# One layer on one core: the recurrence pairs moved from a stage of their own into the second half of attention, with the batch taken in parts of 8, 4 and 4 tiles

### Which function is being tuned?

```python
x = x + attn(layernorm(x))        # q, k, v; rmsnorm and rope; 50*tanh(scores/50); causal softmax; @ wo.T
x = x + wkv(w, u, layernorm(x), ctx)
x = x + ffn(layernorm(x))         # shared expert + top 6 of 16 routed experts

def wkv(w, u, k, v):              # per channel, over the 128 tokens of a tile
    no = maximum(o, u + kt)
    A, Ex = exp(o - no), exp(u + kt - no)
    y = (A * p + Ex * vt) / (A * q + Ex)
    no2 = maximum(w + o, kt)
    A2, E2 = exp(w + o - no2), exp(kt - no2)
    p, q, o = A2 * p + E2 * vt, A2 * q + E2, no2
```

### Which lines change?

1. The order of attention: the 8 first tiles go through all 8 head groups (64 steps), then tiles 8 to 11, then 12 to 15 (32 steps each).
2. Weights are fetched and split once, in 8 pieces of double width for each group, during the first 64 steps, and both parts are stored to `w_split` in memory. In the last 64 steps, where a group lasts 4 steps, they are loaded from there.
3. The stage of the recurrence is gone. A pair's recurrence is cut into 11 slots; one slot goes with each of the last 64 attention steps, and two slots go with each of the first 20 shared-expert steps. VectorE's part of a slot stands at the end of its attention step, behind the lower half of the probabilities. All transposes and logits of a slot use one bank, `R_`; to free it, the attention output and the transposed q and k share `QY_`.
4. VectorE's reciprocal of 1024 columns becomes Ln and Exp on ScalarE and one refining step in multiplications; some subtractions move to GpSimd.
5. All 32 shared-expert steps now follow attention in the pipelined form; the routing comes at step 20. Two scatter rounds instead of three come ahead of the routed experts' weights.

The diff at its core:

```diff
-    xg = nc.dram_tensor("xg", (NSTEP_B * P, DW), F32, kind="Internal").ap()
-    yg = nc.dram_tensor("yg", (NSTEP_B * P, D), F32, kind="Internal").ap()
+    w_split = nc.dram_tensor("w_split", (NG, 2, P, WCOLS), F32, kind="Internal").ap()
+    xg = nc.dram_tensor("xg", (NBLK * P, DW), F32, kind="Internal").ap()
+    xn_rows = nc.dram_tensor("xn_rows", (10, P, DW), F32, kind="Internal").ap()
+    yg = nc.dram_tensor("yg", (NBLK * P, D), F32, kind="Internal").ap()
...
-        def attention(eng, step):
...
-            for i in range(4):
-                step(i, i % 2, i, 0, 0, 0, True, i > 0, i > 1, i > 2)
-            def group(base, gp, last):
-                with eng.Fori(4, B - 1, 2) as b:
-                    s = eng.snap(base + b)
-                    step(s, 0, b, base, gp, gp, True, True, True, True)
-                    step(s + 1, 1, b + 1, base, gp, gp, True, True, True, True)
-                for i in range(3 if last else 4):
-                    step(base + B + i, i % 2, i, base + B, 1 - gp, gp if i < 3 else 1 - gp,
-                         not last, not last or i < 1, not last or i < 2, True)
-            with eng.Fori(0, NSTEP_B - 4 * B + 1, 2 * B) as base:
-                group(base, 0, False)
-                group(base + B, 1, False)
...
-        def mixed_pairs(eng, step):
...
-            step(-1, True, False, False, False, False, False)
-            step(0, True, True, False, False, False, False)
-            step(1, True, True, True, False, False, False)
-            step(2, True, True, True, True, True, False)
-            for q in range(3, NQ - 1):
-                step(q, True, True, True, True, True, True)
-            step(NQ - 1, False, True, True, True, True, True)
-            step(NQ, False, False, True, True, False, True)
-            step(NQ + 1, False, False, False, True, False, False)
...
+        SPLIT = NSTEP_B // 2
+        PITCH = 11
...
+        def pieces_of(s):
+            if not isinstance(s, int) or s < SPLIT - HB:
+                return [s + HB]
+            return {NSTEP_B - 4: [SHARED_AT, SHARED_AT + 1], NSTEP_B - 3: [SHARED_AT + 2, SHARED_AT + 3],
+                    NSTEP_B - 2: [SHARED_AT + 4], NSTEP_B - 1: [SHARED_AT + 5]}.get(s, [])
...
+        def place_of(s):
+            if s < SPLIT:
+                return (s // HB) % 2, s % HB, (s // HB) % NG
+            i = s - SPLIT
+            return (i // 4) % 2, HB + 4 * (i // 32) + i % 4, (i // 4) % NG
...
+        def rec_pe(pe, w, at):
+            p, r = w // PITCH, w % PITCH
+            q, k = p, p - 1
+            front, back, far = p < NQ, 0 <= k < NQ, 0 <= k - 1 < NQ
+            if at == "end" and r == 1 and front:
+                pe.wait_ge(ln_done, 2 * call_front(q) + 1)
+                if far:
+                    pe.wait_ge(loW, 2 * k)
...
+        def rec_dve(dve, w):
+            p, r = w // PITCH, w % PITCH
+            q, k = p, p - 1
+            front, back, far = 0 <= p < NQ, 0 <= k < NQ, 0 <= k - 1 < NQ
+            if (r, back) == (9, True) or (r, far) == (0, True):
+                j, of = (0, k) if r == 9 else (1, k - 1)
+                dve.wait_ge(hiW, 2 * of + j + 1)
+                dve.tensor_tensor(stage[:, j, 1, :], R_[:, :], stage[:, j, 0, :].bitcast(F32),
+                                  ALU.subtract).then_inc(loW, 1)
+            if r == 0 and back:
+                dve.wait_ge(inv_done, k + 1)
+                dve.tensor_tensor(qS[:, :, 0:T], qS[:, :, 0:T], e2[:, :, 1:T + 1], ALU.mult).then_inc(rec_done, 1)
+            if r == 1 and back:
+                dve.wait_ge(two_done, k + 1)
+                dve.wait_ge(first_done, k + 1)
+                dve.tensor_tensor(pS[:, :, 0:T], pS[:, :, 0:T], qS[:, :, 0:T], ALU.mult).then_inc(y_done, 1)
+            if r == 5 and front:
+                dve.wait_ge(a2_done, KC * q + KC)
+                dve.wait_ge(e2_done, q + 1)
+                dve.tensor_tensor_scan(flat(qS), flat(a2), flat(e2), 0.0, ALU.mult, ALU.add).then_inc(qscan, 1)
...
+            if r == 2:
+                dve.wait_ge(kT_in, 2 * q + 2)
+                dve.tensor_tensor_scan(flat(oS), flat(wrst), flat(kS), NEG, ALU.add, ALU.max).then_inc(o_scan, 1)
+            if r in (7, 8):
+                half = slice((r - 7) * KC * (T + 1), (r - 6) * KC * (T + 1))
+                dve.wait_ge(e2v_done, q + 1)
+                dve.tensor_tensor_scan(flat(pS)[:, half], flat(a2)[:, half], flat(e2v)[:, half], 0.0,
+                                       ALU.mult, ALU.add).then_inc(pscan, 1)
+            if r == 8:
+                dve.wait_ge(aA_done, q + 1)
...
+                dve.wait_ge(dE_done, q + 1)
+                dve.wait_ge(qm_done, q + 1)
+                dve.tensor_tensor(qS[:, :, 0:T], qS[:, :, 0:T], dE[:, :, :], ALU.add).then_inc(den_done, 1)
...
+        def attention(eng, step):
+            for s in range(B):
+                step(s, s % 2, *place_of(s))
+            with eng.Fori(1, NG // 2 - 1) as i:
+                for j in range(B):
+                    s = eng.snap(i * B + j)
+                    step(s, j % 2, j // HB, j % HB, i * 2 + j // HB)
+            for s in range(SPLIT - B, NSTEP_B):
+                step(s, s % 2, *place_of(s))
+            for s in range(NSTEP_B, NSTEP_B + 3):
+                step(s, s % 2, 0, 0, 0)
...
+        NAB = 12
+        def shared_of(t):
+            if t < 2 * NAB:
+                return t // NAB, t % NAB
+            return (t - 2 * NAB) // (B - NAB), NAB + t % (B - NAB)
+        def rec_slots(t):
+            return [SPLIT + 2 * t, SPLIT + 2 * t + 1] if t < ROUTE_AT else [None] * 2
...
+                        at = bass.ds(b * PIECE, PIECE)
+                        wait(sp, split_st, 32 * s)
+                        sp.dma_start(xg[bass.ds(s * P, P), :], blank).then_inc(xg_zero, 16)
+                        for h in range(2):
+                            sp.dma_start(w_split[bass.ds(g, 1), h, :, at].rearrange("o p c -> (o p) c"),
+                                         w_hl[h][:, fw, at].bitcast(F32)).then_inc(split_st, 16)
...
+                    if isinstance(s, int) and s >= SPLIT - 4:
+                        i = s - SPLIT
+                        if s == SPLIT:
+                            sp.wait_ge(split_st, 32 * SPLIT)
+                        if i + 4 < 64:
+                            sp_group(i)
+                    if rec:
+                        rec_sp(sp, s - SPLIT)
+                def sp_group(i):
+                    r = i % 4
+                    n = i // 4 + 1
+                    for c in {0: (), 1: (0, 1), 2: (2,), 3: (3,)}[r]:
+                        at = slice(c * D * 2, (c + 1) * D * 2)
+                        if c == 3:
+                            sp.wait_ge(wo_done, SPLIT + 4 * (n - 1))
+                        for h in range(2):
+                            sp.dma_start(w_hl[h][:, n % 2, at].bitcast(F32), w_split[n % NG, h, :, at])\
+                                .then_inc(group_in[n % 2], 16)
...
+                    if back:
+                        pe.wait_ge(p_hi, s - 1)
...
+                    if rec:
+                        rec_pe(pe, s - SPLIT, "mid")
+                    if tail:
+                        pe.wait_ge(oT_hi, s - 2)
...
+                    if rec:
+                        rec_pe(pe, s - SPLIT, "end")
...
+                        hook(slots[0])
                     if back:
...
+                        dve.wait_ge(p_hi, s)
+                        dve.tensor_tensor(pT[:, 1, :, :], heads(ex), pT[:, 0, :, :].bitcast(F32),
+                                          ALU.subtract).then_inc(p_lo, 1)
+                    if rec:
+                        rec_dve(dve, s - SPLIT)
```

More of the change, by code:

```diff
@@ L31 @@
 NG = NH // HG
+HB = B // 2
 IP = 384
@@ new lines, in build @@
+        w_ready, w_hi_pool = sem("w_ready"), sem("w_hi_pool")
+        scattered = [sem(f"scattered{i}") for i in range(4)]
+        x_in, y_st = [sem("x_in0"), sem("x_in1")], [sem("y_st0"), sem("y_st1")]
+        trS, xs_hi, xs_lo, y_out = sem("trS"), sem("xs_hi"), sem("xs_lo"), sem("y_out")
+        g_in = [sem(f"g_in{b}") for b in range(B)]
+        rounds = sem("rounds")
+        cc_done, zeroed, hold_done, stored_by = sem("cc_done"), sem("zeroed"), sem("hold_done"), sem("stored_by")
+        ring = [flat(t)[:, 0:PIECE] for t in (kS, oS, e2v, wrst)]
@@ new lines, in build @@
+        ring_in = [sem(f"ring_in{i}") for i in range(len(ring))]
+        counts = R_
+        xin = [flat(qS)[:, 0:DW], flat(pS)[:, 0:DW]]
+        ysb = [flat(a2)[:, 0:D], flat(e2)[:, 0:D]]
+        GATE, UP, HT_, YS, YF, TX_ = bank[0:2], bank[2:4], bank[4], bank[6:8], bank[5:7], bank[7]
+        SHARED_AT = NG * HB
+        NZERO = NBLK
+        FIRST_AT = SHARED_AT + 2 * HB
+        SPLIT = NSTEP_B // 2
+        PITCH = 11
+        NLATE = 5
+        cj = lambda t, j: t[:, :, :].rearrange("p (c j) t -> p j c t", j=2)[:, j, :, :]
@@ new lines, in place_of, with call_front, call_back, rows_of @@
+        def place_of(s):
```

(244 more changed lines are left out.)

980 lines of the change are left out of this document (393 added, 587 removed).

### What does the profiler show before the change?

The page is one execution under the profiler, slowest core; times in us unless marked ns, Lnnn a source line. Parts: engine busy times, 40 slices in busy tenths (PEclk is TensorE's granted clock), DMA queues, the critical chain, the costliest instruction groups (busy, mean ns, idle before and its releaser), DMA issues. The chain is left out here.

```text
span 2347.7 us, 43901 instructions
## 1 busy us (share of the span) xinstructions
PE 2071.4 (88%) x12188; PEld 1856.1 (79%) x12189; DVE 1191.5 (51%) x2390; ACT 897.8 (38%) x2127; POOL 1002.7 (43%) x1130
## 2 busy tenths in 40 slices
PE   3999999999999999962566686988899999999997
PEld 3888888888888888852555575877799999988887
DVE  5555555555555555559999754322233333333332
ACT  5545445454545454542333211222233333333332
POOL 3333333333333333334545335056442342287874
PEclk9999999999999999985676788999899999999999
DMA  8444444444444444411221245355453353388897
GB/s 311 168 162 164 152 154 163 160 151 157 163 154 153 163 163 152 155 50 42 67 99 50 76 172 207 109 170 180 162 153 120 116 156 116 120 193 197 189 201 198
DMA packets 182578, 351.46 MB, mean 150 GB/s; under 512 B 19456, under 2 KB 72960, under 8 KB 182528
## 3 DMA queue, kind: packets, MB, share of 16 engines
q1 hardware_dynamic: 129056, 240.60, 31.0%
q0 software_dynamic: 21504, 51.13, 9.4%
q10 hardware_dynamic: 31968, 59.12, 7.7%
HBM read 206.60 MB, written 144.18 MB: 149 GB/s over the span
## 5 line engine op out<-in xcount | busy, mean ns | idle before, releaser
L1216 PE MATMUL bank<-w_hi,xT 128*128 x1776 | 481.2, 333 | 19.6 <-issue 17.5
L411 PE MATMUL bank<-w_hi,xT 128*128 128x512 f32 x1024 | 349.9, 403 | 5.3 <-DMA xT<-xT_att 5.3
L1216 PEld LDWEIGHTS bank<-w_hi,xT 128*128 128x128 f32 x1776 | 320.2, 191 | 40.6 <-issue 37.5
L675 DVE TENSOR_TENSOR hT<-bank,hT 128x384 fp32r<-128x384 f32 x143 | 79.6, 556 | 453.1 <-ACT hT L672 405.4
L584 POOL TENSOR_TENSOR rr<-rr,expo 128x4 f32<-128x4 f32 x128 | 128.9, 1007 | 391.1 <-DVE rr L524 391.1
L1216 PE MATMUL bank<-w_lo,xT 128*128 x888 | 289.4, 326 | 0.0
L1226 PE MATMUL bank<-w_hi,hT 128*128 x666 | 232.2, 403 | 16.8 <-issue 11.7
L411 PEld LDWEIGHTS bank<-w_hi,xT 128*128 128x128 f32 x1024 | 193.9, 189 | 46.3 <-issue 5.7
L453 PE MATMUL bank<-w_hi,xT 128*128 128x256 f32 x1024 | 209.3, 287 | 0.0
L672 ACT ACTIVATE hT<-bank 128x384 fp32r<-128x384 f32 x143 | 70.2, 491 | 356.3 <-PE bank L665 311.9
L411 PE MATMUL bank<-w_lo,xT 128*128 128x512 f32 x512 | 202.6, 396 | 0.0
(11 more groups left out here) (217 smaller groups left out, 4731.2 us busy)
## 6 DMA issues: line engine op xcount, KB each, us to landing
xT<-xT_att SPq DMA_DIRECT2D x128, 512.0 KB, 3.5
xg<-aA SPq DMA_DIRECT2D x128, 264.0 KB, 3.6
yg<-aA SPq DMA_DIRECT2D x128, 256.0 KB, 3.8
raw<-in_weights SPq DMA_DIRECT2D x176, 136.0 KB
xT<-xT_ffn SPq DMA_DIRECT2D x32, 512.0 KB
qS<-xg ACTq DMA_DIRECT2D x56, 264.0 KB
pS<-xg ACTq DMA_DIRECT2D x55, 264.0 KB
yg<-a ACTq DMA_DIRECT2D x56, 256.0 KB
```

The costliest lines, as they stand in the source:

```text
L411: last = pe.matmul(bank[par][:, :], xT[:, par, a, c * P:(c + 1) * P], w_hl[w][:, fw, c * 512:(c + 1) * 512], start=n == 0, stop=n == 11)
L675: dve.tensor_tensor(hT[:, 1, :], src[:, 0:IP], hT[:, 0, :].bitcast(F32), ALU.subtract).then_inc(hT_lo, 1)
L1216: last = pe.matmul(out_[:, 0:I], xT[:, par, a, c * P:(c + 1) * P], flat(w_hl[w])[:, bass.ds(at + (c * 2 * I + half_ * I), I)], start=n == ...
```

### What were the times without the change?

| what | value |
|---|---|
| time, median of 3 (lowest to highest) | 2341.51 us (2337.05 to 2346.87) |
| the profiled execution: time, span | 2349.5 us, 2347.7 us |
| busy: PE, PEld, DVE, ACT, POOL | 2071.4, 1856.1, 1191.5, 897.8, 1002.7 us |
| mean granted TensorE clock | 0.937 |
| DMA moved | 351.46 MB, 150 GB/s |

### What did the forecast say?

TensorE was taken to bound attention, VectorE the recurrence stage. From 2341 us, 252 us of TensorE work replace 492, gaining 240; less 65 of waits, traffic and scatter leaves 175, rounded to 2165 us, range 2115 to 2235.

### Faster or slower?

Run time went down by 3.2%.

The changed kernel took 2270.99 us (median of 8 runs, 2265.48 to 2274.42) against 2346.24 us (8 runs) of the kernel before: ratio 0.9681, interval 0.9663 to 0.9700, 75 us or 3.2% faster. The forecast was 2165 us with a range of 2115 to 2235; the direction was right, the gain is less than half of it.

The account below looks back on a forecast made before the run.

Parts of the forecast that it names:

- TensorE bounds attention, at full clock: Attention before the change: TensorE busy 971 of 975 us, 7.6 us for each of 128 steps, at full clock.
- That traffic: First half of attention: 278 KB of piece and 557 KB of stores instead of 136 KB, perhaps 5 us.
- 32 shared steps at 6.3 us, 202 us, plus 30 us of waits in the first 20: Shared experts: a routed block's 6.8 us less row transposes, 32 steps; two slots a step cost 1.5 us on 20.
- not full either: The 174 us of shared experts behind the recurrence stage, taken as not filled by TensorE's work before the change.
- VectorE keeps up at 0.4 us a step, 25 us: Attention steps with slots: VectorE fits under 8.1 us, but uneven slots make TensorE wait 0.4 us a step, 25 us.
- 2.1 us a slot: VectorE's load from the recurrence: 180 us over 88 slots, beside 4.3 us a step in attention.
- TensorE's work for the slots, 36 us in attention: Recurrence's transposes and logits on TensorE: some 6 us a pair, together 50 us over attention and shared steps.
- The extra scatter round, 5 us: Routed experts: an extra scatter among the expert weights costs 5 us.
- The way named for a slower end: VectorE's in-order queue adds each slot's 2.1 us and waits, 4 us on 64 steps; shared steps 10 us: 2431 us.

### Why the forecast had the direction right and the gain too large

The main cause of the outcome: the recurrence, which, before, had a stage of 318 us in which TensorE was busy 168 us at a clock of 0.66, now runs beside attention. With the first 65 slots taken out of attention and run alone, they took 200.7 us; inside it they lengthen the last 64 steps by 87 us (590 against 503 us). Hiding them is worth that difference of 114 us, and the whole showed it: 2389.5 us with the slots alone, 2271.0 with them hidden. It is more than the whole gain: with the slots alone the kernel is 1.9% slower than the kernel before, 2389.5 against 2344.2 us, though that one too had work beside its recurrence, 12 of the shared steps. Stage by stage in the two profiles, recurrence and shared experts fell from 492 to 292 us; of these 200 us the second half of attention took back 93, the first half 12 and the routed experts 17.

**TensorE bounds attention, at full clock: right.** An ordinary step without a slot took 7.6 us, also where more memory traffic ran beside it (252 GB/s instead of 156). That traffic was priced at 5 us. The first 64 steps took 493 instead of 482 us: 6.4 us at the one jump back of a loop (below), 2.5 us in the first four steps, and 0.2 to 0.4 us in every eighth step. Which of it is the traffic was not tried.

**32 shared steps at 6.3 us, 202 us, plus 30 us of waits in the first 20: the step that failed most.** Of the 292 us, the first 21 steps took 178 us, about what the forecast gives them (132 + 14 of slots + 30). But steps 21, 22 and 24 (counted from 0) took 13.4, 14.4 and 23.5 us, together 32 us more than three steps of 6.3. There VectorE works off the routing, the places and the table of blocks, up to 14.2 us in one piece, and the halves of the hidden rows that TensorE needs stand behind it in VectorE's order. In step 22 VectorE worked on the places from 1326.9 to 1337.8 us, wrote the lower half until 1338.7, and TensorE went on at 1338.8 after 6.05 us of idle time. The last step, at the hand-over to the routed experts, took 15.9 us, another 10 above 6.3. The kernel before had the same three stops (steps of 16.2, 18.5 and 17.9 us) inside the 174 us of its shared experts, and there its view of waits names VectorE (1350 to 1523 us):

```profile
PE bank L658 <- DVE hT L675: 27.5, 4, 10.1
```

The forecast saw that this stretch was "not full either" and credited the whole gap to the change, without asking what made it; nothing in the diff removes that work. Cutting the table in four took away the longest stop (11.3 us), but half of that came back three steps later.

**VectorE keeps up at 0.4 us a step, 25 us: too little.** The load was even overestimated: 2.1 us a slot by the stage before, 1.5 us measured ((63.2 - 11 x 4.25) / 11), and 64% busy. The waits came from order. TensorE was idle 45.5 us in the half against 6.2 us without slots, 39 us. Moving the scan out of the slot that also had the statistics brought about 10 us; moving VectorE's whole part in front of the lower half of the probabilities brought about 26 us in that half (564 instead of 590 us) and a ratio of 0.9568. Behind the lower half, as the change has it, VectorE's part waits until GpSimd's part, the mask and ScalarE are through, and then delays the next step's split of q and k.

**TensorE's work for the slots, 36 us in attention: measured 48.** The products are priced about right (2.8 us for a pair's logits and 3.7 for its transposes, against 6 together), but the clock is not 1.00 throughout: 0.96 in the half, 0.99 without the slots, with stretches at the lower of its two levels, 1.2 GHz. Most follow a wait. Three follow no wait: they come right behind the step with four transposes and 24 products of 16 columns (below).

**The extra scatter round, 5 us: 12 to 17.** The routed part took 841.5 instead of 824.1 us (835.8 to 839.8 in four other kernels with the same routed code), and 826.7 with the old order of rounds put back, where the whole took 2259.3 us. A GpSimd round stood ahead of weights that TensorE was about to need, at the fourth change of expert.

Taken together, stage by stage against the profile before with the forecast's prices added: the first half of attention with the start took 7 us more than forecast (its 5 us of traffic counted), the second half with its drain 32 (87 instead of 61 us for the slots, and 5 for a later drain), the shared steps 46 (292 instead of 246: 32 behind VectorE's routing work, 10 in the last step), the routed part 12. These 97 us are most of the 106 between 2165 and 2271; the rest is rounding, the base (the kernel before took 2346 us in 8 runs and not the 2341.5 of the first three), and that the profiled executions are 1 to 3 us off the medians. The way named for a slower end, every slot adding all its time, did not come: a step with a slot costs 1.4 us more, not 4. The improvements tried were run one at a time, never together.

### What carries over to other kernels?

When work is moved beside a bound engine, look at the order in each in-order queue and not at the sum of busy time: put the guest's part on an engine where that engine would wait anyway, not behind the last thing the host's chain produces. Before a gap is credited to a change, name what makes it, and see whether the diff removes that. An idle time that the profile gives to no engine is worth a look at the timeline of the engine that feeds it.

### What did the runs show of the hardware?

An operation of VectorE with two inputs in on-chip memory is held up by one of GpSimd that began just before. In the kernel before (timeline, 1119 to 1126 us):

```profile
1119.11 2.18 POOL L880 TENSOR_TENSOR e2v<-e,vS 128x1024 f32<-128x1024 f32 x1
1119.27 3.10 DVE L941 TENSOR_TENSOR qS<-qS,aA 128x1024 f32<-128x1024 f32 x1
1121.44 3.17 POOL L884 TENSOR_TENSOR vS<-dE,vS 128x1024 f32<-128x1024 f32 x1
1122.48 3.21 DVE L944 TENSOR_TENSOR qS<-qS,dE 128x1024 f32<-128x1024 f32 x1
```

and in the kernel after, where VectorE's part never meets GpSimd's:

```profile
819.77 1.20 DVE L668 TENSOR_TENSOR qS<-qS,aA 128x1024 f32<-128x1024 f32 x1
```

The same multiplication takes 1.20 us alone and 3.10 us when GpSimd began 0.16 us earlier: the 2.02 us that GpSimd still ran, and then its own 1.1. This is one reason why the forecast's 2.1 us a slot, read in the old stage, was too high against 1.5 measured. Another is that the change gave the subtractions of L912, 38.7 us of VectorE between 1060 and 1420 us, to GpSimd; the forecast had not taken them off. The Trainium skill, page "SBUF — State Buffer", section "Who interferes with whom", says that such an instruction of VectorE contends with a GpSimd instruction that reads the same memory, that the port pair they share is an exclusive lock, and that the order of issue decides which of them blocks; this trace agrees, with the 3.10 us explained to 0.1 us. With VectorE's part ahead of the lower half the two do overlap: the scan takes 3.04 instead of 2.30 us and GpSimd's multiplication with the mask 1.22 instead of 0.74 us on average. The kernel is faster all the same.

TensorE's clock fell with no idle time in the step before: the step with 24 products of 16 columns ran with TensorE busy throughout, and the next one partly at the lower level. The same pair of steps two cycles later kept the full clock (after, 851 to 872 and 1050 to 1069 us; the granted clock is the third number from the end):

```profile
851.20:861.90 10.70, 10.70 (x80) 9.83 (x78) 5.88 (x14) 5.85 (x15) 3.28 (x5) 1.00 0.99 356
861.90:871.50 9.60, 9.60 (x54) 8.28 (x54) 6.07 (x12) 2.33 (x6) 2.80 (x3) 0.82 0.86 310
1050.30:1061.00 10.70, 10.70 (x80) 9.83 (x78) 5.97 (x14) 5.86 (x15) 3.28 (x5) 1.00 0.79 299
1061.00:1069.00 8.00, 8.00 (x54) 7.12 (x54) 6.04 (x11) 2.33 (x6) 2.76 (x3) 1.00 0.00 0
```

It fell behind this step in three of four cycles here, and in two of four in the kernel with VectorE's part ahead. So the step alone does not bring it about, and what does is not shown.

At the one place where the 16-step loop body in the first half of attention jumps back, two steps took 11.3 and 10.3 instead of 7.6 us:

```profile
288.70:300.00 11.30, 7.78 (x51) 6.76 (x50) 5.12 (x14) 5.60 (x14) 4.14 (x6) 0.95 0.69 226
300.00:310.30 10.30, 10.30 (x49) 8.72 (x49) 3.48 (x10) 2.79 (x6) 2.51 (x3) 0.72 0.35 124
```

TensorE was idle for 3.5 us with no releaser, and then ran the next step at a granted clock of 0.72. The steps laid out in full have no such stop. What the engine waited for there was not tried.
